# New step orders in two attention cycles, with two chunks turned early and x and mask loaded ahead of expert weights

### What is the reference?

```python
def _L0_xattn_ref(x_q, x_k, x_v, attn_mask, Wq, bq, Wk, bk, Wv, bv, Wo, bo, n_heads):   # n_heads = 16
    Q, K, V = ...                                            # projections, split in heads of 32
    scores = jnp.einsum('bhqd,bhkd->bhqk', Q, K) * scale
    scores = jnp.where(attn_mask[:, None, :, :], -jnp.inf, scores)
    A = jax.nn.softmax(scores, axis=-1)
    out = jnp.einsum('bhqk,bhkd->bhqd', A, V)
    ...
    return jnp.einsum('btd,od->bto', out, Wo) + bo

x = x + _L0_xattn_ref(_layernorm(x), ctx_1024, ctx_1024, mask_BxSxS2_bk1, ..., 16)
x = x + _L0_ffn_ref(_layernorm(x), ...)      # router: top 2 of 8 experts, and 2 shared experts
```

### What does the change do?

The orders of ONE and TWO are new. In ONE, chunks 0 and 1 of the turned probabilities are made at the end of the pass before (next p_turn 0 and 1), and in TWO chunk 5 joins chunk 4 there. x_turn, rank, the maxima and the projections change places. In ONE, rank's product moves from the bank m_ps to bank 3 of s_ps, with a wait for the maxima that read this bank, and o_turn no longer waits for the slots; that wait stands in front of the first scores of a batch instead. The add of x and the output bias (GpSimd) moves from the step x_turn to the step mask. In SyncE's queue the third x tile and the second mask tile of a batch stand ahead of the expert weights.

```diff
     ONE:
-     next scores 0, start clock 12, new p_turn 0, new p_turn 1, old o_add, next max 0, next max 1, next exp 0,
-            new pv 0, new p_turn 2, new pv 1, old h_norm, old h_turn, next max 2, next max 3, next exp 1, new p_turn 3,
-            old router, after mask, after x_turn, new pv 2, next exp 2, new pv 3, new o_norm, old rank,
-            after q_proj 0, after q_proj 1, next exp 3, after q_proj 2, new o_turn, after q_proj 3, next sums, after q_cast 0,
+     next scores 0, start clock 12, new pv 0, new p_turn 2, old o_add, next max 0, new pv 1, new p_turn 3, old h_norm,
+            old h_turn, next max 1, next max 2, new pv 2, next exp 0, next max 3, old router, new pv 3, after x_turn,
+            next p_turn 0, next exp 1, after q_proj 0, old rank, new o_norm, after q_proj 1, next exp 2, new o_turn, after q_proj 2,
+            after q_proj 3, next exp 3, next p_turn 1, after mask, next sums, after q_cast 0,
             new o_proj 0, new o_proj 1, new o_proj 2, new o_proj 3, last o_add, last h_norm, last clock 12
     TWO:
-     next scores 0, start clock 12, new p_turn 5, next max 0, new pv 4, next max 1, next exp 0, old h_turn, new p_turn 6,
-            new pv 5, next exp 1, old router, new p_turn 7, next max 2, next max 3, new pv 6, next exp 2, new pv 7, next exp 3,
-            new o_norm, old rank, next scores 1, next p_turn 0, new o_turn, next max 4, next p_turn 1, next exp 4, next pv 0,
-            new o_proj 0, new o_proj 1, next max 5, next p_turn 2, next exp 5, next pv 1, new o_proj 2, new o_proj 3, next max 6,
-            next max 7, next exp 6, new o_add, next p_turn 3, after mask, after x_turn, next pv 2, next exp 7, after q_proj 0,
-            after q_proj 1, new h_norm, next sums, after q_proj 2, after q_proj 3, after q_cast 0, after q_cast 1, next pv 3,
-            next p_turn 4, last clock 12
+     next scores 0, start clock 12, new pv 4, next max 0, new p_turn 6, next max 1, next exp 0, old h_turn, new pv 5,
+            next exp 1, next max 2, next max 3, old router, new p_turn 7, new pv 6, next exp 2, new pv 7, next exp 3, new o_norm,
+            old rank, next scores 1, next p_turn 0, next p_turn 1, new o_turn, next max 4, next exp 4, next pv 0, new o_proj 0,
+            new o_proj 1, next max 5, next p_turn 2, next exp 5, next pv 1, next max 6, next max 7, next exp 6, after x_turn,
+            new o_proj 2, new o_proj 3, next exp 7, new o_add, next p_turn 3, next pv 2, after q_proj 0, after q_proj 1, next sums,
+            new h_norm, after mask, after q_proj 2, after q_proj 3, after q_cast 0, next pv 3, next p_turn 4, next p_turn 5,
+            after q_cast 1, last clock 12
...
+        r_bank = {ONE: bank[3], TWO: m_ps[:], WIDE: m_ps[:]}
...
-            def tiles(width, b, first):
+            def tiles(width, b, first, begun=0):
...
-                with sp.Fori(0, TB - 2) as i:
+                with sp.Fori(begun, TB - 2) as i:
...
+                        x_load(b * TB + 2, (b * TB + 2) * P)
+                        mask_load(width, b * TB + 1, first)
+
                         wait_apart(sp, v_ps, BASE + 2 * (b + 1), sp_waited)
                         load_experts(*shared, b * (SHARED // B), SHARED // B, shared_in)
                         load_experts(*routed, b * (EARLY // B), EARLY // B, early_in)
-                        tiles(width, b, first)
+                        tiles(width, b, first, begun=1)
...
                         norm_x(t + 1)
+                    if step == ("x_turn" if width is WIDE else "mask"):
                         nc.gpsimd.tensor_tensor(acc[:, ds((t + 1) * D, D)], x_sb[:], bo_row[:], ALU.add).then_inc(xb_ok, 1)
...
                         pe.wait_ge(o_ok, BASE + t + 1)
-                        pe.wait_ge(slot_ok, BASE + t)
+                        if width is not ONE:
+                            pe.wait_ge(slot_ok, BASE + t)
                         turn(m_ps, o_h).then_inc(o_turned, 1)
...
                             pe.wait_ge(v_ok, BASE + (b + 1) * 2)
+                            pe.wait_ge(slot_ok, BASE + t)
...
+                        if width is ONE and "next" in tiles:
+                            wait_apart(pe, max_ok, BASE + H * (tiles["next"] + 1), pe_waited)
                         pe.wait_ge(hot_ok, t + 1)
-                        nc.tensor.matmul(m_ps[:, E:2 * E], before[:], picked[:], start=True, stop=True)
-                        nc.tensor.matmul(m_ps[:, 2 * E:3 * E], ones[:], picked[:], start=True,
+                        nc.tensor.matmul(r_bank[width][:, E:2 * E], before[:], picked[:], start=True, stop=True)
+                        nc.tensor.matmul(r_bank[width][:, 2 * E:3 * E], ones[:], picked[:], start=True,
                                          stop=True).then_inc(rank_ps, 1)
...
-                        link(nc.vector.tensor_tensor(place[:], m_ps[:, E:2 * E], carry[:], ALU.add))
+                        link(nc.vector.tensor_tensor(place[:], r_bank[width][:, E:2 * E], carry[:], ALU.add))
...
-                        link(nc.vector.tensor_tensor(carry[:], m_ps[:, 2 * E:3 * E], carry[:], ALU.add))
+                        link(nc.vector.tensor_tensor(carry[:], r_bank[width][:, 2 * E:3 * E], carry[:], ALU.add))
```

More of the change, by code:

```diff
@@ L120 @@
 STEPS = {
-    ONE: """next scores 0, start clock 12, new p_turn 0, new p_turn 1, old o_add, next max 0, next max 1, next exp 0,
-            new pv 0, new p_turn 2, new pv 1, old h_norm, old h_turn, next max 2, next max 3, next exp 1, new p_turn 3,
-            old router, after mask, after x_turn, new pv 2, next exp 2, new pv 3, new o_norm, old rank,
-            after q_proj 0, after q_proj 1, next exp 3, after q_proj 2, new o_turn, after q_proj 3, next sums, after q_cast 0,
+    ONE: """next scores 0, start clock 12, new pv 0, new p_turn 2, old o_add, next max 0, new pv 1, new p_turn 3, old h_norm,
+            old h_turn, next max 1, next max 2, new pv 2, next exp 0, next max 3, old router, new pv 3, after x_turn,
+            next p_turn 0, next exp 1, after q_proj 0, old rank, new o_norm, after q_proj 1, next exp 2, new o_turn, after q_proj 2,
+            after q_proj 3, next exp 3, next p_turn 1, after mask, next sums, after q_cast 0,
@@ L125 @@
             new o_proj 0, new o_proj 1, new o_proj 2, new o_proj 3, last o_add, last h_norm, last clock 12""",
-    TWO: """next scores 0, start clock 12, new p_turn 5, next max 0, new pv 4, next max 1, next exp 0, old h_turn, new p_turn 6,
-            new pv 5, next exp 1, old router, new p_turn 7, next max 2, next max 3, new pv 6, next exp 2, new pv 7, next exp 3,
-            new o_norm, old rank, next scores 1, next p_turn 0, new o_turn, next max 4, next p_turn 1, next exp 4, next pv 0,
-            new o_proj 0, new o_proj 1, next max 5, next p_turn 2, next exp 5, next pv 1, new o_proj 2, new o_proj 3, next max 6,
-            next max 7, next exp 6, new o_add, next p_turn 3, after mask, after x_turn, next pv 2, next exp 7, after q_proj 0,
-            after q_proj 1, new h_norm, next sums, after q_proj 2, after q_proj 3, after q_cast 0, after q_cast 1, next pv 3,
-            next p_turn 4, last clock 12""",
+    TWO: """next scores 0, start clock 12, new pv 4, next max 0, new p_turn 6, next max 1, next exp 0, old h_turn, new pv 5,
+            next exp 1, next max 2, next max 3, old router, new p_turn 7, new pv 6, next exp 2, new pv 7, next exp 3, new o_norm,
[3 more added lines that the diff above has]
+            new h_norm, after mask, after q_proj 2, after q_proj 3, after q_cast 0, next pv 3, next p_turn 4, next p_turn 5,
+            after q_cast 1, last clock 12""",
```

### What does the profiler show before the change?

One profiled execution on the slowest core, in us unless ns is written; L12 is line 12 of the kernel. 1 busy time (PEld: TensorE's weight loads), 2 busy tenths in 40 slices (PEclk: granted clock), 3 DMA queues, 4 the chain that ended last, 5 costly groups with the idle time before them and its releaser, 6 DMA issues.

```text
span 835.7 us, 16553 instructions
## 1 busy us (share of the span) xinstructions
PE 731.2 (87%) x4790; PEld 585.2 (70%) x4791; DVE 486.4 (58%) x1523; ACT 243.8 (29%) x774; POOL 270.7 (32%) x330
## 2 busy tenths in 40 slices
PE   0859999988598989889897789999999998999996
PEld 0537777865468878788775557777777775888885
DVE  6344666662256676676752564444444457677775
ACT  0034456651115445444450022222222240000000
POOL 5222333331122232233311459953700015122221
PEclk9887999998799999999997999999999999999999
DMA  9451111211023010103100725545322323222222
GB/s 332 149 166 27 40 38 38 65 39 52 8 78 129 15 36 29 39 14 125 40 27 26 253 77 175 193 159 173 103 100 100 100 76 101 75 89 87 75 90 86
DMA packets 39499, 75.83 MB, mean 91 GB/s; under 512 B 7632, under 2 KB 13776, under 8 KB 38928
## 3 DMA queue, kind: packets, MB, share of 16 engines
q1 hardware_dynamic: 26688, 40.27, 14.9%
q0 software_dynamic: 7568, 25.43, 9.2%
q10 hardware_dynamic: 5184, 9.44, 3.0%
HBM read 48.65 MB, written 26.48 MB: 90 GB/s over the span
## 4 chain that ended last, share of the span: by engine, by line
PE 67%; DVE 16%; issue 8%; ACT 3%; SPq 3%; DMA 2%; DVEq 1%; POOL 0%; POOLq 0%; ACTq 0%
PE s_ps L902 12%; PE s_ps L938 9%; PE m_ps L775 7%; PE o_ps L834 6%; PE o_ps L955 5%; PE m_ps L922 4%; PE o_ps L922 3%; PE s_ps L768 3%; PE p_ps L824 3%; PE m_ps L704 3%; DVE ln L1069 2%; PE m_ps L810 2%; PE s_ps L855 2%; PE s_ps L798 2%; PE p_ps L704 2%
## 5 line engine op out<-in xcount | busy, mean ns | idle before, releaser
L834 PE MATMUL o_ps<-bias_v,p_sb 128*128 128x96 f32 (+2 forms) x768 | 104.3, 284 | 11.5 <-DVE p_sb L1210 9.1
L834 PEld LDWEIGHTS o_ps<-bias_v,p_sb 128*128 128x128 f32 x768 | 98.3, 201 | 16.6 <-DVE p_sb L1210 10.7
L902 PE MATMUL s_ps<-big_r,q_r 128*128 x432 | 103.5, 395 | 1.1 <-DVE q_r L1373 1.1
L1000 ACT ACTIVATE probs<-probs,neg_max 128x128 f32<-128x128 f32 (+1 forms) x192 | 81.5, 429 | 57.7 <-DVE neg_max L1206 57.7
L902 PEld LDWEIGHTS s_ps<-big_r,q_r 128*128 128x128 f32 x432 | 79.9, 188 | 23.3 <-issue 7.3
L938 PE MATMUL s_ps<-big_r,q_r 128*128 128x512 f32 x336 | 81.8, 400 | 2.6 <-DVE big_r L1302 1.9
L938 PEld LDWEIGHTS s_ps<-big_r,q_r 128*128 128x128 f32 x336 | 63.2, 191 | 16.5 <-DVE big_r L1302 2.7
L635 POOL DMA_INDIRECT expert_in<-h_sb,slot_u x32 | 32.8, 1024 | 120.9 <-DVE slot_u L1258 115.1
L1004 ACT COPY p_sb<-p_ps 128x512 f32<-128x512 f32 x64 | 36.5, 582 | 117.1 <-PE p_ps L824 117.1
L775 PE MATMUL m_ps<-big,o_t 128*128 128x512 f32 x128 | 65.0, 645 | 2.3 <-ACT o_t L991 2.3
L768 PE MATMUL s_ps<-x_t,big 128*128 128x128 f32 x512 | 63.3, 281 | 0.7 <-ACT x_t L988 0.7
(11 more groups left out here) (212 smaller groups left out, 1353.1 us busy)
## 6 DMA issues: line engine op xcount, KB each, us to landing
expert_out<-probs ACTq DMA_DIRECT2D x36, 256.0 KB, 2.0
big<-in_L_ffn_routed_w_dram SPq DMA_DIRECT2D x12, 512.0 KB, 8.4
big<-in_L_ffn_routed_w_dram POOLq DMA_DIRECT2D x12, 512.0 KB, 6.2
x_sb<-expert_in SPq DMA_DIRECT2D x19, 256.0 KB, 2.5
xn<-expert_in SPq DMA_DIRECT2D x19, 256.0 KB, 2.8
x_sb<-in_x_dram SPq DMA_DIRECT2D x17, 256.0 KB, 2.7
big<-in_mask_BxSxS_bk_dram SPq DMA_DIRECT2D x4, 1024.0 KB, 9.0
out_dram<-acc SPq DMA_DIRECT2D x16, 256.0 KB, 2.0
```

The source lines that it names most:

```text
L834: ins = nc.tensor.matmul(o_ps[:, h * DH:h * DH + cols], p_sb[n % 2][:, k * P:(k + 1) * P], vals[width][:, tile_k * D + h * DH:tile_k * D + ...
L902: ins = nc.tensor.matmul(bank[k], row_part[k][i][:, c * P:(c + 1) * P], big_r[:, ds(at[k] + (ring_at[j] + c * 2 * F), 2 * F)], start=c == ...
L1000: nc.scalar.activation(p, p, ACT.Exp, bias=neg_max[:, h:h + 1], scale=-1.0, accum_out=row_sum[:, h:h + 1]).then_inc(exp_ok, 1)
```

### How long did it take before?

| what | value |
|---|---|
| time, median of 3 runs | 837.62 us (836.69 to 838.13) |
| the profiled execution: its time, its span | 837.46 us, 835.7 us |
| mean granted TensorE clock | 0.957 |
| busy in the span: PE, DVE, ACT, POOL | 87%, 58%, 29%, 32% |
| ONE, stretch 130 to 155 us: PE, DVE, ACT, POOL busy | 23.68, 17.41, 12.80, 12.41 us |
| TWO, stretch 355 to 380 us: PE, DVE, ACT, POOL busy | 22.72, 17.81, 12.00, 8.00 us |
| ONE: one period | 18.2 us (scores at 102.02 and 120.18) |
| TWO: one period | 25.1 us (x_turn at 356.53 and 381.64) |
| the slot chain of rank on DVE, first start to last end | 131.80 to 133.19 us; 201.84 to 202.82 us |
| o_norm on DVE | 0.69 us |
| chain of waits that ended last, by engine | PE 67%, DVE 16%, issue 8% |

### What happened to the run time?

The edit saved 0.96% of the run time.

| | before | after |
|---|---|---|
| time, median (lowest to highest) | 837.15 us (836.44 to 838.13, 4 runs) | 829.30 us (827.48 to 830.53, 4 runs) |
| ratio, 95% interval | | 0.9904 (0.9879 to 0.9928) |
| the profiled execution: time, span | 837.46, 835.7 us | 827.48, 825.8 us |
| mean granted TensorE clock | 0.957 | 0.965 |

What follows compares the result with a forecast made beforehand. TensorE was taken as the bound, so a new order could only win back waits. Six ONE cycles at +0.25 us (+1.5), TWO net 0, less some 0.6 us at batch starts, gave 838.5 us, range 831.5 to 843.5.

Steps and rivals of the forecast that it cites:

- The earlier loads of x and mask touch no TensorE wait that I find: SyncE's queue: loading x and mask earlier was claimed to remove no TensorE wait.
- 0.6 us for the start of the batches together: Batch starts: some 0.6 us was taken off the sum for them.
- TWO cycle: net 0: Batch 1 passes, 25.1 us each: waits removed and waits added were claimed to cancel, net 0 us.
- three waits that go (2.3 us): TWO cycle: waits of 0.43, 0.66 and 1.19 us were to vanish, with chunks turned earlier and maxima ahead of the router.
- three that come (2.4 us): TWO cycle: new waits of about 1.5 us at x_turn, 0.7 us at the router and 0.2 us at pv 0.
- ONE cycle: net +0.25 us: Batch 0 passes, 18.2 us each: new waits were to outweigh removed ones by 0.25 us, over six cycles +1.5 us.
- The wait at o_turn: ONE cycle: o_turn behind rank, slot chain and o_norm on VectorE, covered only by q_proj 1: about 1.0 us new wait.
- the one at q_proj 0: ONE cycle: q_proj 0, only one p_turn after x_turn, was to wait about 0.24 us.
- Three old waits of 0.95 us together: ONE cycle: waits of o_turn (0.34), pv 0 (0.37) and router (0.24 us) were all to go.
- the new waits mostly vanishing and TWO keeping 1 us a cycle: Faster case: router and o_turn waits mostly vanish and TWO keeps 1 us a cycle, 832 us; chance of faster 0.36.

### Why was the prediction wrong?

The main cause of the measured gain has two parts, and the prediction had put both at about nothing: the third x tile loaded ahead of the expert weights (5.8 us, interval 3 to 8, with the queue alone changed), and two maxima of the TWO pass placed ahead of the router, which takes a wait of 1.19 us and the falls of TensorE's clock behind it out of batch 1 (6.7 us, interval 4 to 9, with the new TWO order alone; 9.7 us, interval 5 to 14, with only these two maxima moved in the old one). The new ONE order gives about 5 us back (ratio 0.9843 with the old one put back in the kernel after, 0.9904 with the new one).

- **"The earlier loads of x and mask touch no TensorE wait that I find": wrong.** The trace of before had it. In the first pass of batch 0 VectorE waited 7.14 us for x, and through the cast of q TensorE's second scores waited 8.19 us. With only the loads moved these scores start at 58.2 in place of 63.5 us and the kernel's ratio is 0.9931. The sum was made from steady passes and allowed 0.6 us for the start of the batches together.
- **"TWO cycle: net 0": the step that failed most.** The step set three waits that go (2.3 us) against three that come (2.4 us). These were read nearly rightly: all three old ones went, and x_turn waits 1.36 us where 1.5 was forecast, the router 0.5 where 0.7 was, and pv 0 has no wait where 0.2 was forecast, so by waits alone a pass gains 0.4 us. The failed term is the clock, which the sum put at nothing, and with it the length of the pass before, 25.1 us. That was taken from one pass that lay between two falls of the granted clock; the mean of five was 26.1 us. A pass with a fall took 26.7 us: the clock was 0.58 on average for 4 us behind the wait of 1.19 us in front of scores 1. With only the two maxima moved in the old order that wait is gone, no stretch of 25 us from 285 to 410 us is below 1.00, and the passes take 24.0 us. After, five passes take 24.7 us on average, at a clock of 1.00. Put back alone in the kernel after, the late maxima make the passes 27.2 us and the kernel 1.8% slower than with them early.
- **Which wait matters.** The wait that the change adds at x_turn is longer (1.36 us) than the one it removes (1.19 us), and in the passes of the kernel after no fall follows it. So in these traces the length of a wait alone does not tell whether a fall follows. In the steady passes and the pass of the second tile of batch 1, the falls stand behind waits of 0.96 to 1.19 us that are followed by scores on 32 rows, turns and pv, and not behind each of them (none follows the one at 372.94 us before); behind x_turn come output and query projections. Why the place decides was not tried and stays open. The Trainium skill, page "TensorE: Matmul & The Clock Gate", section "A second HAM failure mode: psum-queue depth-cycling", describes a kernel whose frequent short idles between groups of matmuls let the clock go back and forth between its levels; by that page the stretches of 1.2 GHz in batch 1 belong to short repeated waits. The traces agree for the wait in front of scores 1 (granted clock 0.93 in three of four stretches with it, 1.00 in all four without), but not for every repeated wait: those of 0.51 and 1.36 us in each pass of the kernel after are followed by no fall. The kernel that the Trainium skill describes there worked in bf16 through a queue of PSUM banks; no run here shows whether the banks play a part.
- **"ONE cycle: net +0.25 us": right direction, a term missing.** The wait at o_turn was forecast at 1.0 us and is 0.80; the one at q_proj 0 is 0.24 as forecast. Three old waits of 0.95 us together went, as forecast. The missed term is 0.99 us in front of the scores: GpSimd's add of x and bias, moved to the step mask, falls on VectorE's multiplication of norm, which takes 1.67 us in place of 0.18 and holds up the cast of q. The pass is 19.0 us against 18.2. With that add moved back to x_turn in the ONE cycle alone the wait is gone and the pass is 18.1 us. The Trainium skill, page "SBUF — State Buffer", section "SBUF: two separate sides", says that a VectorE operation with two SBUF inputs and a GpSimd operation that reads SBUF take one shared pair of ports as an exclusive lock, so that whichever starts first has it and the other is held until that one is done. The traces agree that one is held: both end within 0.04 us of each other, and the multiplication takes 0.18 us when the add lies elsewhere. Which came first does not fit as recorded, since the held multiplication starts at 111.65 us and the add at 112.01; GpSimd is busy with other operations right up to the add, and spans on GpSimd are rough. This wait, too, can have slow stretches behind it: once in the profiled execution of the kernel after (behind the scores at 172.28 us, clock 0.83 from 170 to 180 us), and pass after pass in one execution of a kernel with the same ONE order (the kernel after with the two maxima late), where the passes took 20.6 us.
- **The range** ended at 831.5 us. Its lower end counted on the new waits mostly vanishing and TWO keeping 1 us a cycle by that, and had nothing for the clock or for more than 0.6 us at the start of the batches. The measured 829.30 us lies 2.2 us below it.

What stays open: how often the clock falls in the ONE passes of the kernel after. Its profiled execution has 19.0 us a pass until the last scores at 172.28 us, behind which it falls. Put back, the old ONE order saves about 5 us (ratio 0.9843, against 0.9904), where 0.8 us a pass is 4.1 us over five, and the intervals would hold some falls too. Each kernel was traced in one execution; that falls differ from one execution to the next is seen in the mean granted clock of the runs (0.957 to 0.966 in 19 runs of the kernel before).

### What carries over to other kernels?

Before a pass is priced, measure several of the same kind, with the granted clock beside them: a small wait in a busy loop can cost more than its length, and one swap that removes it (here two maxima ahead of the router, 9.7 us) can be worth as much as a whole new order (6.7 us). Read the start of a loop by itself, on the engine behind the waiting one; a small load queued behind large ones that nobody needs yet can be had ahead of them by a move of two lines (here 5.8 us). When an operation of GpSimd is moved in time, look at which two-input operations of VectorE it will now lie beside.

### What did the runs show of the hardware?

- Waits of about 1 to 1.2 us, once a pass, on a TensorE busy for 22.5 of 25 us, were followed in a part of the passes by a granted clock mostly at its lower level (0.58 on average over 4 us); a wait of 1.36 us at another place in the pass was not.
- A VectorE operation on 128x16 elements, 0.18 us by itself, was recorded at 1.67 us beside an add of 128x512 on GpSimd. It shows as a longer duration, not as idle time, so it is found by comparing the durations of the same operation.
- An x tile of 256 KB issued behind six weights of 512 KB took 8.8 us to land (issued at 48.13 us, used at 57.18 us); with the load ahead of them the median of two x loads was 2.6 us.
- The same ONE passes, with the same waits, took 19.0 us in one execution at a clock of 1.00 and 20.6 us in another at 0.91 to 0.92. Ten or more runs of one kernel spread by 8 to 12 us from lowest to highest (836.0 to 847.7 us with the late maxima, 830.0 to 839.2 in 19 runs of the kernel before).
